# Correlation frames split by the residue of x modulo three with taps paired e and e+3, and layer 1's normalised input with four samples interleaved

### What is the reference?

```python
# layer 0: where is the digit in each 64 x 64 frame?
k = digit_mean[::-1, ::-1][None, None]              # 28 x 28
fc = conv_general_dilated(frames, k, (1, 1), 'VALID')   # 37 x 37 a frame
x = softmax(fc.reshape(b, t, -1), -1)
x = relu(x @ where_w1 + where_b1)
... # two more products give z_where; the digit is cut out, coded, decoded, put back
# layer 1: a 3 x 3 complex convolution over the spectrum
X = rfftn(x, axes=(-2, -1))
Yr = conv(Xr, wr) - conv(Xi, wi) + b_real
Yi = conv(Xr, wi) + conv(Xi, wr) + b_imag
x = irfftn(Yr + iYi)
# layer 2: a 3 x 3 convolution, last row and column zero;  layer 3: gates from sums of products
```

### Which lines change?

The frames in `cut` are kept as three residues of x modulo three, each padded from 64/3 to 22 columns, so that a tap reads runs of 13 neighbouring floats instead of every third one. The two pixels of a tap become e and e+3 instead of e and e+1, and the tap table is laid out for that. VectorE makes both 64-row originals with twelve copies that read every third float; each of the two DMA transfers then copies one of them, shifted by one element, to the other 64 rows. In layer 1 the normalised input and its transform hold four samples side by side for each position, where each sample had a row of its own; `normalise`, `half_rest`, the fold and the moments write and read at a step of four floats, and the mixing matmul reads 17 runs of four floats where it read 68 floats 67 apart. Layers 2 and 3 keep their layout.

```diff
@@ -41,12 +41,15 @@
 SETUP = 26
 LINKS = 20
 B_LINKS = 19
+XP = 22
+FS = PH * XP
+PAIRED = [6 * (e // 3) + e % 3 for e in range(TAPS)]
 VP = 6
 
 
 SIGNALS = {
     "raw_loaded": 256, "squares": 1, "sums": 1, "variance": 1, "deviation": 1, "stats": 1, "xn_ready": 1,
-    "vector_link": LINKS, "xd_loaded": 64, "xd_copied": 1, "conv": 4, "conv_copied": 4, "conv_max": 1, "max_turned": 1,
+    "vector_link": LINKS, "xd_loaded": 32, "xd_copied": 1, "conv": 4, "conv_copied": 4, "conv_max": 1, "max_turned": 1,
     "max_diag": 1, "max_spread": 1, "conv_shifted": 1, "conv_exp": 1,
     "where_h1": 1, "where_h1_copied": 1, "where_h2": 1, "where_h2_copied": 1, "where_z": 1, "where_zz": 1,
@@ -127,11 +130,13 @@
     w = {}
     k = a["L0_conv_digit_mean"][::-1, ::-1]
     t = np.zeros((TAPS, 2, N, PH, CO), np.float32)
-    for e in range(2 * TAPS):
-        for ph in range(PH):
-            if 0 <= e - ph < D:
-                for y in range(CO):
-                    t[e // 2, e % 2, y:y + D, ph, y] = k[:, e - ph]
+    for i, first in enumerate(PAIRED):
+        for j in range(2):
+            for ph in range(PH):
+                x = first + 3 * j - ph
+                if 0 <= x < D:
+                    for y in range(CO):
+                        t[i, j, y:y + D, ph, y] = k[:, x]
     w["toep"] = t.reshape(TAPS, 128, CM).transpose(1, 0, 2)
     t = np.zeros((PH, CO, XS, 2 * HID + 1), np.float32)
     w1 = a["L0_conv_where_w1"].reshape(CO, CO, 2 * HID)
@@ -223,8 +228,8 @@
         raw = sb("raw", 4096)
         x1 = sb("x1", 4096)
         digit = sb("digit", S * 128)
-        cut = sb("cut", 8200)
-        frm = sb("frm", 4096)
+        cut = sb("cut", FR * FS + 8)
+        frm = sb("frm", 4098)
 
         fcb = sb("fcb", KB * SH * NH)
         small = sb("small", 1712)
@@ -316,12 +321,10 @@
 
             def layer0_copies(a):
 
-                sp.wait_ge(on["xn_ready"], a * per["xn_ready"] + 1)
-                for h in range(2):
-                    for q in (2 - 2 * h, 3 - 2 * h):
-                        u = q // 2
-                        sp.dma_start(rows(cut, 64 * h, 64 * h + 64, 1 - h + 2048 * q, (256, S), (1, 256)),
-                                     rows(frm, 64 * u, 64 * u + 64, 256 * (q % 2), (512, S), (1, 256))).then_inc(on["xd_loaded"], 16)
+                sp.wait_ge(on["xd_copied"], a * per["xd_copied"] + 1)
+                m = FR // 2 * FS
+                sp.dma_start(rows(cut, 64, 128, 0, (1, m)), rows(cut, 0, 64, 1, (1, m))).then_inc(on["xd_loaded"], 16)
+                sp.dma_start(rows(cut, 0, 64, 1 + m, (1, m)), rows(cut, 64, 128, m, (1, m))).then_inc(on["xd_loaded"], 16)
 
             def layer0_profiles(a):
 
...
@@ -603,12 +607,12 @@
                 v = view(bsmall, BRS, (1, 32))
                 nc.scalar.activation(v, v, ACT.Sqrt).then_inc(on["b_deviation"], 1)
 
-            def half_rest(t, i, k, row):
+            def half_rest(t, i, k, frames, step):
 
                 act.wait_ge(on["b_scales"], t * per["b_scales"] + k)
                 for p in range(VP, 8):
                     for s_ in range(SH):
-                        ins = nc.scalar.activation(view(work, XNB + row * (SH * p + s_), (1, 64)), half(i, 512 * p + 64 * s_, (1, 64)), ACT.Identity,
+                        ins = nc.scalar.activation(view(work, XNB + frames * p + (1 if step > 1 else N) * s_, (step, 64)), half(i, 512 * p + 64 * s_, (1, 64)), ACT.Identity,
                                                    bias=view(bsmall, BNM + SH * p + s_, (1, 1)), scale=view(bsmall, BRS + SH * p + s_, (1, 1)))
                 ins.then_inc(on["b_xn_rest"], 1)
 
...
@@ -816,8 +821,10 @@
 
                 dve.wait_ge(on["xn_ready"], a * per["xn_ready"] + 1)
                 for u in range(2):
-                    ins = nc.vector.tensor_copy(rows(cut, 64 * u, 64 * u + 64, 1 - u + 4096 * u, (256, 2 * S), (1, 256)),
-                               rows(frm, 64 * u, 64 * u + 64, 0, (256, 2), (512, S), (1, 256)))
+                    for q in range(2):
+                        for ph in range(PH):
+                            ins = nc.vector.tensor_copy(rows(cut, 64 * u, 64 * u + 64, 1 - u + FS * 32 * (2 * u + q) + XP * ph, (4 * FS, S), (FS, 4), (1, XP)),
+                                                        rows(frm, 64 * u, 64 * u + 64, 256 * q + ph, (512, S), (64, 4), (3, XP)))
                 ins.then_inc(on["xd_copied"], 1)
 
             def layer0_max(a):
...
@@ -931,7 +938,7 @@
                 if a is not None and i == 0:
                     layer0_diag(a)
 
-                source, dst = half(i, 0, (512, VP), (64, SH), (1, 64)), view(work, XNB, (SH * row, VP), (row, SH), (1, 64))
+                source, dst = half(i, 0, (512, VP), (64, SH), (1, 64)), view(work, XNB, (SH * NA, VP), (1, SH), (SH, 64)) if k == 1 else view(work, XNB, (SH * N, VP), (N, SH), (1, 64))
                 wide = lambda o: view(bsmall, o, (SH, VP), (1, SH), (0, 64))
                 blink(nc.vector.tensor_tensor(dst, source, wide(BRS), ALU.mult), t)
                 nc.vector.tensor_tensor(dst, dst, wide(BNM), ALU.add).then_inc(on["b_xn_ready"], 1)
@@ -939,21 +946,21 @@
             def half_norm1(g, t, i):
 
                 dve.wait_ge(on["x1_copied"], g * per["x1_copied"] + 4 * i + 4)
-                normalise(t, i, 1, NA)
+                normalise(t, i, 1)
                 dve.wait_ge(on["b_xn_ready"], t * per["b_xn_ready"] + 1)
                 dve.wait_ge(on["b_xn_rest"], t * per["b_xn_rest"] + 1)
-                xn = lambda n1: view(work, XNB + n1, (NA, 32), (1, 32))
+                xn = lambda n1: view(work, XNB + SH * n1, (SH * NA, 8), (1, SH), (SH, 32))
                 v = lambda o: view(bsmall, o, (1, 32))
                 nc.vector.tensor_tensor(v(BTV), v(BST), v(BRS), ALU.mult)
                 dve.wait_ge(on["out_stored"], t * per["out_stored"] + 16)
 
-                fold = view(work, ZZ, (32, 32), (1, 32))
+                fold = view(work, ZZ, (128, 8), (32, SH), (1, 32))
                 blink(nc.vector.tensor_tensor(fold, xn(0), xn(32), ALU.subtract), t)
                 prods = view(work, ZZ + 1024, (1024, 2), (32, 32), (1, 32))
                 blink(nc.vector.tensor_tensor(prods, view(work, ZZ, (0, 2), (32, 32), (1, 32)), view(tab["cos_sin"], 0, (N, 2), (0, 32), (1, 32)), ALU.mult), t)
-                nc.vector.tensor_reduce(view(work, XNB + N + 1, (1, 2), (NA, 32)), prods, AX, ALU.add)
-
-                nc.vector.scalar_tensor_tensor(view(work, XNB + N, (NA, 32)), v(BNM), float(N), v(BTV), ALU.mult, ALU.add).then_inc(on["moments"], 1)
+                nc.vector.tensor_reduce(view(work, XNB + SH * (N + 1), (SH, 2), (SH * NA, 8), (1, SH)), prods, AX, ALU.add)
+
+                nc.vector.scalar_tensor_tensor(view(work, XNB + SH * N, (SH * NA, 8), (1, SH)), v(BNM), float(N), v(BTV), ALU.mult, ALU.add).then_inc(on["moments"], 1)
 
             def half_inverse(t, i):
 
...
@@ -1067,7 +1074,7 @@
                 for n in range(first, last):
                     j, e = n // TAPS, n % TAPS
                     ins = mm(bank(j, 0, CM, 0, (XS, 32), (1, XS)), view(tab["toep"], CM * e, (1, CM)),
-                             view(cut, 1 + 64 * 32 * j + 2 * e, (64, 32), (3, XS)), start=e == 0, stop=e == TAPS - 1)
+                             view(cut, 1 + FS * 32 * j + XP * (PAIRED[e] % 3) + PAIRED[e] // 3, (FS, 32), (1, XS)), start=e == 0, stop=e == TAPS - 1)
                     if e == TAPS - 1:
                         ins.then_inc(on["conv"], 1)
 
@@ -1251,7 +1258,7 @@
 
                 pe.wait_ge(on["v_loaded"], t * per["v_loaded"] + per["v_loaded"])
                 pe.wait_ge(on["dft_copied"], t * per["dft_copied"] + per["dft_copied"])
-                row = lambda n1: view(work, VV + n1, (NA, KB * SH))
+                row = lambda n1: view(work, VV + SH * n1, (SH * NA, KB), (1, SH))
                 e = lambda j: view(mix_e, 64 * j, (1, 64))
 
                 behind = {0: [(e(0), N + 1), (e(1), N + 2)], 1: [(e(2), N)], 2: [(e(3), N)], 3: [(e(3), N)]}
```

More of the change, by code:

```diff
@@ L485, in _ @@
             nc.gpsimd.memset(view(small, NX, (1, FR)), 0.0).then_inc(cleared, 1)
-            nc.gpsimd.memset(view(cut, 8192, (1, 8)), 0.0).then_inc(cleared, 1)
+            nc.gpsimd.memset(view(cut, FR * FS, (1, 8)), 0.0).then_inc(cleared, 1)
+            nc.gpsimd.memset(view(frm, 4096, (1, 2)), 0.0).then_inc(cleared, 1)
             nc.gpsimd.sem_inc(on["out_stored"], 16)
@@ L499, in _ @@
             act.wait_ge(loaded, TABLES)
-            act.wait_ge(cleared, 4)
+            act.wait_ge(cleared, 5)
             def layer0_squares(a):
                 act.wait_ge(on["raw_loaded"], a * per["raw_loaded"] + per["raw_loaded"])
-                nc.scalar.activation(frm[:, :], raw[:, :], ACT.Square).then_inc(on["squares"], 1)
+                nc.scalar.activation(view(frm, 0, (1, 4096)), raw[:, :], ACT.Square).then_inc(on["squares"], 1)
                 act.wait_ge(on["variance"], a * per["variance"] + 1)
@@ L671, in turn @@
                     half_root(t, 1)
```

(15 more changed lines are left out.)

### What does the profiler show before the change?

One profiled execution on the slowest core, in us unless ns is written; L12 is line 12 of the kernel. 1 busy time (PEld: TensorE's weight loads), 2 busy tenths in 40 slices (PEclk: granted clock), 3 DMA queues, 4 the chain that ended last, 5 costly groups with the idle time before them and its releaser, 6 DMA issues.

```text
span 22193.4 us, 260798 instructions
## 1 busy us (share of the span) xinstructions
PE 14474.6 (65%) x105344; PEld 8482.7 (38%) x105344; DVE 9084.9 (41%) x10394; ACT 6100.1 (27%) x12350; POOL 357.2 (2%) x72
## 2 busy tenths in 40 slices
PE   5666666666666666666666666666666666666664
PEld 2433333334333333343333333433333333333332
DVE  3434434444344344443443444434434444344443
ACT  1222222222222222222232222222322222223222
POOL 0000000000000000000000000000000000000000
PEclk8777787777777777777777777787777777777777
DMA  3544544445445444454454444544444445444443
GB/s 71 105 98 97 108 95 104 97 99 107 96 98 106 96 103 99 97 109 95 99 105 97 102 99 96 110 95 99 103 100 102 99 94 111 93 101 101 100 104 81
DMA packets 2650916, 2204.34 MB, mean 99 GB/s; under 512 B 1264320, under 2 KB 2542159, under 8 KB 2559415
## 3 DMA queue, kind: packets, MB, share of 16 engines
q1 hardware_dynamic: 2649998, 2189.40, 46.3%
HBM read 1335.69 MB, written 719.30 MB: 93 GB/s over the span
## 4 chain that ended last, share of the span: by engine, by line
PE 48%; DMA 20%; DVE 12%; ACT 8%; SPq 6%; issue 5%; ACTq 0%; DVEq 0%
PE PS L1069 20%; DMA work<-zs 5%; PE PS L1248 3%; ACT cut L497 3%; DMA cut<-frm 3%; PE PS L1296 3%; PE PS L1297 3%; PE PS L1298 3%; PE PS L1267 3%; PE PS L1306 3%; PE PS L1282 3%; DMA out_dram<-work 2%; PE PS L1284 2%; PE PS L1160 2%; DMA ys<-fcb 2%
## 5 line engine op out<-in xcount | busy, mean ns | idle before, releaser
L1069 PE MATMUL PS<-cut,t_toep 128*111 128x416 f32 x7680 | 4427.6, 742 | 177.8 <-DMA cut<-frm 177.8
L1069 PEld LDWEIGHTS PS<-cut,t_toep 128*111 128x111 f32 x7680 | 1442.5, 189 | 2961.8 <-issue 2761.6
L1267 PE MATMUL PS<-work,mix_w 128*64 128x68 f32 x16384 | 1091.3, 302 | 1383.3 <-DMA work<-zs 1383.3
L497 ACT ACTIVATE work<-PS 96x504 f32<-96x504 f32 (+4 forms) x1920 | 1008.7, 555 | 2840.0 <-PE PS L1298 2039.2
L971 DVE TENSOR_TENSOR x<-x,PS 128x256 f32<-128x256 f32 x1024 | 385.9, 419 | 3384.0 <-PE PS L1284 3384.0
L1267 PEld LDWEIGHTS PS<-work,mix_w 128*64 128x64 f32 x16384 | 1032.1, 178 | 1420.0 <-issue 1337.3
L497 ACT ACTIVATE fcb<-PS 128x476 f32<-128x476 f32 (+2 forms) x896 | 610.0, 681 | 3438.5 <-PE PS L1267 2129.1
L984 DVE SCALAR_TENSOR_TENSOR x<-work,t_live,x 128x2048 f32<-128x2048 f32 x128 | 301.0, 2352 | 2945.3 <-DMA work<-y2s 2945.3
L1248 PE MATMUL PS<-work,t_dft 128*128 128x469 f32 (+1 forms) x1280 | 806.0, 800 | 922.7 <-DVE work L956 922.7
L497 ACT ACTIVATE cut<-PS 32x112 f32<-32x112 f32 (+1 forms) x2560 | 986.5, 385 | 1068.7 <-PE PS L1132 1001.0
L611 ACT ACTIVATE work<-x,bsmall 128x64 f32<-128x64 f32 x3072 | 1059.8, 427 | 248.5 <-DVE bsmall L929 248.5
(11 more groups left out here) (164 smaller groups left out, 20027.6 us busy)
## 6 DMA issues: line engine op xcount, KB each, us to landing
work<-zs SPq DMA_DIRECT2D x256, 1139.0 KB, 12.5
work<-xs SPq DMA_DIRECT2D x128, 1408.0 KB, 6.9
ys<-fcb SPq DMA_DIRECT2D x256, 578.0 KB, 6.5
y2s<-work SPq DMA_DIRECT2D x128, 1056.0 KB, 5.5
raw<-x_dram SPq DMA_DIRECT2D x1024, 128.0 KB, 2.8
cut<-frm SPq DMA_DIRECT2D x256, 512.0 KB, 7.8
frm<-pd SPq DMA_DIRECT2D x512, 256.0 KB, 7.7
cut<-rnd SPq DMA_DIRECT2D x512, 256.0 KB, 9.9
```

What stands on the lines that cost most here:

```text
L497: return nc.scalar.activation(o, i, ACT.Copy)
L1069: ins = mm(bank(j, 0, CM, 0, (XS, 32), (1, XS)), view(tab["toep"], CM * e, (1, CM)), view(cut, 1 + 64 * 32 * j + 2 * e, (64, 32), (3, XS)) ...
L1267: ins = mm(o, l, row(r_), start=j == 0 and m == 0, stop=m == len(terms) - 1 and n1 > 0, skip_group_check=True)
```

### What were the times without the change?

| | before |
|---|---|
| runs | 22198.12, 22208.35, 22211.62 us; median 22208.35 |
| profiled execution | 22195.26 us; span 22193.4 us (347 us a group) |
| PE, PEld, DVE, ACT busy | 65%, 38%, 41%, 27% |
| granted TensorE clock, mean | 0.78 |
| PE L1069, correlation | 4427.6 us, 7680 records |
| PE L1267, mixing by `mix_w` | 1091.3 us, 16384 records |
| DVE L937, normalising in place, 1536 elements | 938.8 us, x384 |
| DVE L916, contiguous reduction, 2048 elements | 875.1 us, x384, 2279 ns each |
| DVE L951, fold, 1024 elements | 1225 ns each |
| DMA cut<-frm, 512 KB each | 7.8 us from issue to landing |
| DMA work<-zs, 1139 KB each | 12.5 us |
| DMA work<-xs, 1408 KB | 6.9 us |
| chain that ended last | PE 48%, DMA 20%, DVE 12%, ACT 8%, SPq 6%, issue 5% |

### What was expected?

The prediction took alternating chains of TensorE, VectorE and DMA as the bound, the correlation filling TensorE's waits. Terms of -7 -3 -0.5 +4 +5 -2 gave -3.5 us a group, -224 over 64: 21,990 us, range 21,650 to 22,380.

### Faster or slower?

The edit saved 1.3% of the run time.

| | before | after |
|---|---|---|
| median | 22209.99 us (22198.12 to 22217.48, 4 runs) | 21922.72 us (21914.35 to 21926.13, 4 runs) |
| ratio | | 0.9871, 95% interval 0.9853 to 0.9888 |
| span of the profiled execution | 22193.4 us | 21912.6 us |
| PE, DVE busy | 14474.6, 9084.9 us | 12807.0, 9587.5 us |
| granted TensorE clock, mean | 0.78 | 0.755 |

The account below looks back on a forecast made before the run.

Parts of the forecast that it names:

- A record of 416 columns: Correlation matmuls in the first half: contiguous runs of 13 bring 569 ns near 355, so 46 records take 16.3 us, not 26.17.
- Only what outlasts a wait counts: First half: the correlation fills TensorE's waits; 7 us gained before layer 2's windows, 3 us on the last 40 records.
- the wait for the statistics: First half, ahead of the statistics: a further 0.5 us a group gained by the shorter correlation.
- The start of the correlation: First 13 taps, behind VectorE's copies and 2.2 MB by DMA: finish near 5199.5 instead of 5195.8, 4 us lost.
- VectorE's twelve strided copies: Ahead of the copies by DMA: twelve copies of 704 floats take 7 to 9 us against 4.59 for the former two.
- Writing and folding layer 1's input four floats apart: Layer 1 on VectorE: L936, L937 and L951 at 1.77 against 1.11 ns an element lose 2.4 us a half, 5 a group.
- Mixing gains about 2 us: Layer 1's 124 mixing records, 7.78 us, shrink about 2 us only at full clock; counts in the second half alone.
- the sum of -3.5 us: Whole group: -7 -3 -0.5 +4 +5 -2 us, or -224 us over 64 groups.
- the two waits that the correlation had outlasted: First half: the wait for layer 2's windows, 7 us gained, and that of the last 40 records, 3 us gained.
- The way to a slower kernel that had been named: Strided VectorE work costs twice as much and copies land 4 us later still: +5 us a group, 22,530 us; slower 0.27.

### Why was the prediction right?

The time was forecast at 21,990 us and came at 21,923; the sum said 3.5 us a group less, the runs 4.5. The main cause of the gain is the step at which the correlation's matmuls read their frames: every third float before, runs of 13 now. With everything else of the change in place and only this step put back, the kernel took 22,761 us, 839 us more.

- *A record of 416 columns (a matmul shows as two) falls from 569 to about 355 ns.* Held, within 6%: 46 records take 17.23 us instead of 26.17, 375 ns each, 0.90 ns a column instead of 1.37. The granted clock is 1.00 in both stretches, so it is not what differs. Where it was 0.50, a record took the same either way, 694 and 695 ns. The Trainium skill, "SBUF — State Buffer", section "Door 1: The DMA port swizzle", says that SBUF is read in lines of 16 bytes and that full bandwidth needs at least two hits to a line; at a step of three floats, four floats touch three lines. By that rule the old read is the slow one, and this case's trace agrees at the full clock, with 1.37 against 0.90 ns. The same note puts at 4 fp32 how far one can stride for free; read as a step of up to four floats, this does not fit the trace, where a step of three cost half as much again.
- *Only what outlasts a wait counts.* Held. In the first half, the stretch from the inverse transform to layer 2's matmuls fell by 7.8 us (7.5 forecast, with the wait for the statistics), and that from layer 3's input to its gates by 3.1 (3 forecast). The correlation lost 22.3 us of busy time a group (4427.6 - 3002.7 over 64), and these two stretches became 10.9 us shorter; the rest had been hidden in waits or went against the later start of the first 13 taps.
- *The start of the correlation loses 4 us.* The size came out near, 3.0 us in the means between the start of mixing and the inverse transform (+5.7 behind mixing, -2.7 in it), but with luck, since two errors offset each other. The prediction had the first 13 taps end last, and 3.7 us later than before. In the means they ended only 1.6 us later (29.0 us after the start of mixing, 27.4 before): VectorE's copies and the two DMAs behind them took 19.0 us where up to 22 had been put. The other 1.4 us was not in the prediction: TensorE then waited 1.3 us for the rows of `ys`. The store of `ys` was queued behind 2.1 MB of copies and needed 15.4 us instead of 7.9 until the load behind it was issued. With the copies cut to 2 frames of 64 it was 8.0 us, and the kernel took 21,530 us, 392 us less.
- *No other stretch has a term in the prediction.* That left out two stretches of the first half that grew. The inverse transform takes 1.0 us longer on average, and this is a matter of the clock: in the 26 groups in which it ran at a granted clock of 1.00 throughout it took 8.05 us, as before; in the other 38, at a mean of 0.82, it took 9.76. Before, where no wait stood ahead of it, 63 of 64 groups had the full clock; with only the step of the read put back, where none does either, again 63. The stretch from layer 2's matmuls to layer 3's input is 0.8 us longer, nearly all of it between the issue of the store of `y2s` and the issue of its load (5.7 us before, 6.4 after, 5.8 with only the step put back). Why is not known.
- *VectorE's twelve strided copies take 7 to 9 us.* Slightly too high: 6.70 us, 0.79 ns a float. DMA needed 12.3 us from the first issue to the first tap (13 forecast).
- *Writing and folding layer 1's input four floats apart costs 2.4 us in each half.* Right in size, +2.34 and +2.58 us, but not by its own working: at its rate (1.77 against 1.11 ns, taken from a reduction with a larger step) the three instructions come to 2.8 us more, not 2.4. In the trace they came to 3.0 more, the two elementwise operations 2.9 instead of 1.76 us each and the fold 1.96 instead of 1.23. Some of it was given back, because the fold had waited 0.5 us in the first half and 0.3 in the second for a store of the output, and waits no longer.
- *Mixing gains about 2 us, only where the clock is full, and it counts only in the second half.* Right in kind, a little low in size: 2.6 to 2.7 us in each half. At a granted clock of 1.00 a record takes 29.5 ns instead of 61, at 0.50 56.5 instead of 61. In the first half the wait ahead of the inverse transform took the gain. With the layer-1 layout alone the kernel took 22,361 us, 153 us slower than before; with the correlation's layout alone 21,811 us, 111 us faster than both together. So half of the change works against the other.

Against the sum of -3.5 us, the start was 1.0 us better than its term, mixing in the second half 0.6, the two waits that the correlation had outlasted 0.4, layer 1's layout 0.1. The stretches that had no term (the inverse transforms, layer 2's rows, the transform's way to mixing, the second half's windows) came to about +1.4 us together. That gives -4.2 us a group, as measured between the landmarks of the traces; the medians of the runs say -4.5. So part of the closeness is offsetting errors, while the terms that carry the gain held by themselves. The way to a slower kernel that had been named (VectorE's strided work at twice its cost, the copies 4 us later still) did not come: that work cost 4.9 us a group against 5 in the sum, and the copies landed sooner than forecast.

### What carries over to other kernels?

Where a matmul's moving rows lie a few floats apart, compare its time per column with a contiguous one at the same granted clock; here it was 1.37 against 0.85 ns, at the full clock. Then ask, stretch by stretch, what waited for it: of 22.3 us a group that the correlation was relieved of, 10.9 shortened a stretch and 4.5 arrived in the end. A new layout is paid by whoever writes it, and its copies delay what is queued behind them: time its halves apart, since one may carry the other.

### What did the runs show of the hardware?

- The step at which TensorE reads its moving rows cost time only at the full clock. A record of the correlation (416 columns of float32) took 564 ns at a step of three floats and 370 in runs of 13 where the granted clock was 1.00, but 694 and 695 ns where it was 0.50 (medians over the whole trace, from the starts of records two apart).
- Nearly the same holds for the mixing matmuls, pairs that write the two 64-row halves of a bank, 68 columns a record. With 68 floats 67 apart they ran at one pace whatever the clock, 61 ns at 0.50 and 61 at 1.00; with runs of four floats it was 56.5 and 29.5. So the stepped read had kept the engine from using the full clock when it was granted.
- Elementwise work of VectorE in float32 is not free of the step either: 128x1536 with the output four floats apart took 2.87 us instead of 1.76, with input and output so 2.90; 128x1024 with two such inputs took 1.96 instead of 1.23. A second strided operand added next to nothing.
- Two DMAs within SBUF of 1056 KB each (in the page's KB), in runs of 16.9 KB a partition, with a store of 1156 KB issued 2 us behind them, kept the DMA share at 0.96 for 11 us, at 206 GB/s; the store took 15.4 us until its load could be issued, 7.4 more than where the copies were small.
